# Half of the normalisation of x moves from VectorE to ScalarE in the key pass of a linear attention

### What does this kernel compute?

```python
x = x + involution(_gn(x))     # block 0: weights per pixel from two 1x1 and one 3x3 convolution
x = x + attention(_gn(x))      # block 1

def _gn(v, G=32, eps=1e-5):
    g = v.reshape(B_, G, C_ // G, H_, W_)
    return ((g - mean(g)) / sqrt(var(g) + eps)).reshape(v.shape)

# block 1, 8 heads
q = softplus(proj(Wq, bq));  k = softplus(proj(Wk, bk));  v = proj(Wv, bv)
kv = einsum('bpmn,bpcn->bpmc', k, v)
norm = 1.0 / einsum('bpnc,bpc->bpn', q, sum(k, axis=-1) + EPS)
out = einsum('bpnm,bpmc,bpn->bpcn', q, kv, norm)
```

### Which lines change?

`xs` gets four buffers, which lie in `xn`, the tile that the involution used for its normalised rows and that is free by then; its former place in the arena is left unused. The second half of the channels (h = 1) is normalised by ScalarE, with an Identity activation that has the scale and the shift per partition. It does so three pairs ahead: pairs 0 to 2 before its loop, and pair u + 3 behind its work on pair u. VectorE keeps the first half, two pairs ahead. Each half has a semaphore of its own, and the rounding waits for both. ScalarE waits for the end of the involution before it writes the first buffers.

```diff
@@ -74,6 +74,7 @@
 
 Y_SLOTS = 4
 X_SLOTS = XT_SLOTS = 4
+XS_SLOTS = 4
 K_SLOTS = 2
 
 
@@ -177,7 +178,8 @@
             return arena[:, at[0] - n:at[0]]
 
 
-        xs = piece(2 * HALVES * 2 * P).rearrange("p (s t h n) -> p s t h n", s=2, t=2, h=HALVES)
+        xs = xn[:, :, :, :, :].rearrange("p s h r c -> p (s h r c)").rearrange("p (s t h n) -> p s t h n", s=XS_SLOTS, t=2, h=HALVES)
+        piece(2 * HALVES * 2 * P)
         k_act = piece(2 * 2 * CH).rearrange("p (s n) -> p s n", s=2)
         k_sb = piece(K_SLOTS * 2 * CH).rearrange("p (s t m) -> p s t m", s=K_SLOTS, t=2)
         k_parts = piece(2 * 2 * CH).bitcast(FP16).rearrange("p (s n t m) -> p s n t m", s=2, n=2, t=2)
@@ -277,7 +279,7 @@
         wq_stored = sem("wq_stored")
         parts_stored = [sem(f"parts_stored{n}") for n in range(X_SLOTS)]
         q_loaded = [sem("q_loaded0"), sem("q_loaded1")]
-        x_scaled = sem("x_scaled")
+        x_scaled = [sem(f"x_scaled{h}") for h in range(HALVES)]
         x_high = sem("x_high")
         xs_ready = sem("xs_ready")
         kz_mm = sem("kz_mm")
@@ -433,7 +435,7 @@
 
                     pool.wait_ge(x_high, u + 1)
                     nc.gpsimd.tensor_tensor(x_parts[:, u % X_SLOTS, 1, :, :, :].rearrange("p t h m -> p (t h m)"),
-                                            xs[:, u % 2, :, :, :].rearrange("p t h m -> p (t h m)"),
+                                            xs[:, u % XS_SLOTS, :, :, :].rearrange("p t h m -> p (t h m)"),
                                             x_parts[:, u % X_SLOTS, 0, :, :, :].rearrange("p t h m -> p (t h m)"),
                                             ALU.subtract).then_inc(xs_ready, 1)
 
@@ -605,6 +607,14 @@
                 sum_x1(NB - 1)
                 gn_guess(1)
 
+                def scale_x(u):
+
+                    if u >= XS_SLOTS:
+
+                        act.wait_ge(xs_ready, u - XS_SLOTS + 1)
+                    nc.scalar.activation(xs[:, u % XS_SLOTS, :, 1, :], X[:, 1, bass.ds(u * 2 * COLS, 2 * COLS)].rearrange("p (t m) -> p t m", t=2),
+                                         ACT.Identity, bias=gn_shift[:, 1:2], scale=gn_rstd[:, 1:2]).then_inc(x_scaled[1], 1)
+
                 def k_step(u, par):
 
                     k = k_sb[:, u % K_SLOTS, :, :].rearrange("p t m -> p (t m)")
@@ -630,8 +640,15 @@
                     nc.scalar.activation(k_parts[:, par, 0, :, :], ps[:, K_BANK + par, :].rearrange("p (t m) -> p t m", t=2), ACT.Identity,
                                          scale=w_scale[:, UP_K:UP_K + 1]).then_inc(k_high, 1)
 
+                act.wait_ge(gn_ready, 2)
+                act.wait_ge(inv_ready, ROWS)
+                act.wait_ge(x1_done, PAIRS)
+                for u in range(3):
+                    scale_x(u)
                 for u in range(PAIRS):
                     k_step(u, u % 2)
+                    if u + 3 < PAIRS:
+                        scale_x(u + 3)
                 k_high_out(PAIRS - 1, 1)
 
                 def q_log(t, par):
@@ -942,26 +959,25 @@
                     for slot in range(XT_SLOTS):
                         nc.vector.memset(xt_parts[:, slot, n, :, :, P:XT_READ].rearrange("p t h m -> p (t h) m"), value)
 
-                def scale_x(u, par):
-
-                    if u >= 2:
-
-                        dve.wait_ge(xs_ready, u - 1)
+                def scale_x(u):
+
+                    if u >= XS_SLOTS:
+
+                        dve.wait_ge(xs_ready, u - XS_SLOTS + 1)
+                    nc.vector.tensor_scalar(xs[:, u % XS_SLOTS, :, 0, :], X[:, 0, bass.ds(u * 2 * COLS, 2 * COLS)].rearrange("p (t m) -> p t m", t=2),
+                                            gn_rstd[:, 0:1], gn_shift[:, 0:1], ALU.mult, ALU.add).then_inc(x_scaled[0], 1)
+
+                def round_x(u):
+
                     for h in range(HALVES):
-                        ins = nc.vector.tensor_scalar(xs[:, par, :, h, :], X[:, h, bass.ds(u * 2 * COLS, 2 * COLS)].rearrange("p (t m) -> p t m", t=2),
-                                                      gn_rstd[:, h:h + 1], gn_shift[:, h:h + 1], ALU.mult, ALU.add)
-                    ins.then_inc(x_scaled, 1)
-
-                def round_x(u, par):
-
-                    dve.wait_ge(x_scaled, u + 1)
+                        dve.wait_ge(x_scaled[h], u + 1)
                     if u >= X_SLOTS:
 
                         dve.wait_ge(kz_mm, u - X_SLOTS + 1)
                         dve.wait_ge(xt_turned[u % XT_SLOTS], 16 * (u // X_SLOTS))
                         dve.wait_ge(parts_stored[u % X_SLOTS], 16 * (u // X_SLOTS))
                     nc.vector.tensor_copy(x_parts[:, u % X_SLOTS, 0, :, :, :].rearrange("p t h m -> p (t h m)"),
-                                          xs[:, par, :, :, :].rearrange("p t h m -> p (t h m)")).then_inc(x_high, 1)
+                                          xs[:, u % XS_SLOTS, :, :, :].rearrange("p t h m -> p (t h m)")).then_inc(x_high, 1)
 
                 def k_bias(u, par):
 
@@ -987,15 +1003,15 @@
 
                 dve.drain()
                 for u in range(2):
-                    scale_x(u, u)
-                    round_x(u, u)
+                    scale_x(u)
+                    round_x(u)
                 for u in range(PAIRS + 2):
                     if u + 2 < PAIRS:
-                        scale_x(u + 2, u % 2)
+                        scale_x(u + 2)
                     if u < PAIRS:
                         k_bias(u, u % 2)
                     if u + 2 < PAIRS:
-                        round_x(u + 2, u % 2)
+                        round_x(u + 2)
                     if 1 <= u <= PAIRS:
                         k_sum(u - 1, 1 - u % 2)
                     if u >= 2:
```

### What does the profiler show before the change?

The page is one execution under the profiler, slowest core; times in us unless marked ns, Lnnn a source line. Parts: engine busy times, 40 slices in busy tenths (PEclk is TensorE's granted clock), DMA queues, the critical chain, the costliest instruction groups (busy, mean ns, idle before and its releaser), DMA issues.

```text
span 800.5 us, 15319 instructions; the slowest of 8 cores (794.7 to 800.5 us)
## 1 busy us (share of the span) xinstructions
PE 713.3 (89%) x5740; PEld 589.8 (74%) x5740; DVE 672.3 (84%) x924; ACT 545.8 (68%) x1125; POOL 465.7 (58%) x272
## 2 busy tenths in 40 slices
PE   1007899999999999999986999999999999999997
PEld 0004799999999999999974777777777677777775
DVE  5776799999999999999997999999998355555555
ACT  0001477777666667677653888888888899999994
POOL 0500599999999999999972444444332344445443
PEclk9656999999999999999998999999999999999999
DMA  8990000000000000000004877877879365655653
GB/s 235 328 321 34 2 1 2 2 1 2 1 2 1 1 2 1 2 1 1 2 1 106 165 184 187 182 183 183 185 184 208 110 210 183 212 192 204 211 197 119
DMA packets 109680, 86.97 MB, mean 109 GB/s; under 512 B 70692, under 2 KB 87976, under 8 KB 109608
## 3 DMA queue, kind: packets, MB, share of 16 engines
q1 hardware_dynamic: 109608, 86.01, 38.4%
HBM read 35.39 MB, written 33.82 MB: 86 GB/s over the span
## 4 chain that ended last, share of the span: by engine, by line
PE 63%; DVE 22%; issue 5%; SPq 4%; DMA 3%; ACT 1%; DVEq 1%; POOLq 0%; ACTq 0%
PE ps L1219 17%; PE ps L1330 10%; PE ps L1184 8%; PE ps L1379 7%; PE ps L1213 6%; DVE arena L972 5%; DVE arena L951 5%; DVE ps L979 5%; PE ps L1129 4%; SPq L343 4%; PE ps L1169 3%; PE ps L1391 3%; DMA X<-x_in 3%; DVE arena L963 3%; DVE arena L876 2%
## 5 line engine op out<-in xcount | busy, mean ns | idle before, releaser
L876 DVE TENSOR_TENSOR arena<-ps,arena 128x1536 f32<-128x1536 f32 (+1 forms) x192 | 296.2, 1573 | 10.9 <-PE ps L1213 6.1
L422 POOL TENSOR_TENSOR place<-arena 128x1536 f32<-128x1536 f32 x32 | 111.0, 3468 | 61.0 <-DVE arena L876 61.0
L435 POOL TENSOR_TENSOR arena<-arena 128x512 f16<-128x512 f32 x64 | 74.5, 1164 | 122.2 <-DVE arena L963 122.2
L445 POOL TENSOR_TENSOR arena<-arena 128x512 f32<-128x512 f32 x64 | 81.2, 1268 | 98.7 <-ACT arena L661 98.7
L1219 PE MATMUL ps<-consts,arena 128*128 128x128 f32 x896 | 116.2, 278 | 1.6 <-DVE arena L876 1.1
L422 POOL TENSOR_TENSOR arena<-arena 128x1536 f32<-128x1536 f32 x31 | 107.7, 3476 | 9.4 <-DVE arena L876 9.3
L1219 PEld LDWEIGHTS ps<-consts,arena 128*128 128x128 f32 x896 | 100.9, 143 | 15.0 <-issue 12.8
L1310 PE MATMUL ps<-arena 128*128 128x258 f16 x768 | 96.0, 274 | 6.9 <-DVE arena L985 1.2
L1299 PE MATMUL ps<-wk_parts,arena 128*128 128x256 f16 x768 | 94.2, 272 | 3.7 <-POOL arena L435 3.7
L1310 PEld LDWEIGHTS ps<-arena 128*128 128x128 f16 x768 | 69.0, 96 | 33.7 <-DVE arena L985 23.0
L1330 PE MATMUL ps<-arena,place 128*128 128x512 f16 x384 | 88.4, 379 | 0.0
(11 more groups left out here) (152 smaller groups left out, 1362.1 us busy)
## 6 DMA issues: line engine op xcount, KB each, us to landing
x_store<-arena SPq DMA_DIRECT2D x64, 256.0 KB, 2.5
arena<-x_store SPq DMA_DIRECT2D x64, 256.0 KB, 3.0
out_dram<-X SPq DMA_DIRECT2D x31, 512.0 KB, 3.0
X<-x_in SPq DMA_DIRECT2D x13, 1024.0 KB, 23.6
X<-x_in SPq DMA_DIRECT2D x6, 512.0 KB, 16.4
arena<-arena SPq DMA_TRANSPOSE x64, 3.1
consts<-consts_in SPq DMA_DIRECT2D x1, 616.0 KB
out_dram<-X SPq DMA_DIRECT2D x2, 256.0 KB, 2.1
```

Of the source, the lines that this page charges most:

```text
L422: nc.gpsimd.tensor_tensor(total, prod[:, rows, 0:KW, :], prod[:, rows, 2 * KW:TAPS, :], ALU.add).then_inc(sum_two, 1)
L435: nc.gpsimd.tensor_tensor(x_parts[:, u % X_SLOTS, 1, :, :, :].rearrange("p t h m -> p (t h m)"), xs[:, u % 2, :, :, :].rearrange("p t h m ...
L445: nc.gpsimd.tensor_tensor(q_sb[:, par, h, :], q_sb[:, par, h, :], q_act[:, par, h, :], ALU.add).then_inc(q_ready, 1)
L876: return nc.vector.tensor_tensor(prod[:, r:r + 2, tap:tap + taps, :].rearrange("p r k (g c) -> p r k g c", c=GC), weight[:, :, weights_at: ...
```

### What were the times without the change?

| | |
|---|---|
| time, median of 3 | 802.86 us (800.84 to 802.88) |
| the profiled execution | 802.45 us, span of its slowest core 800.5 us |
| spans of the 8 cores | 794.7 to 800.5 us, granted clock 0.961 to 0.995 |
| busy over the span: PE, DVE, ACT, POOL | 89%, 84%, 68%, 58% |
| key pass | from about 430 to 618 us of the span |
| DMA, mean over the span | 109 GB/s; packets of 86.97 MB |

### Faster or slower?

Slower: a run takes 0.63% more time than it did.

The changed kernel took 806.8 us (median of 6, 806.33 to 808.41), the kernel before 802.39 us in the same comparison (median of 6). The ratio is 1.0063, 95% interval 1.0052 to 1.0074: slower by 4 to 5 us, where 791 us was forecast. The profiled execution's slowest core spans 806.4 us.

The account below looks back on a forecast made before the run. The prediction took ScalarE's load as the key pass's new limit, at 2.70 us a pair against 2.90: 0.20 us over about 60 pairs, 12 us saved, giving 791 us, from 784.5 to 798, with faster at 0.9.

Parts of the forecast that it names:

- ScalarE is the new limit, nearer its lower figure: Key pass: with the added operation ScalarE's work, 2.68 to 2.83 us a pair, sets the pace; taken as 2.70.
- ScalarE's longer round: Key pass, slower side: it delays the sum of k on top of late DMA transfers; 2.94 us, 805 us; slower 0.05.
- the DMA traffic is the danger: Key pass: transposes and stores, 0.80 of DMA time, may land late and hold the fp16 rounding; 805 us; slower 0.05.
- The size of ScalarE's operation: ScalarE's added normalisation in the key pass: 0.32 us, half of a 128x512 operation of 0.63, at most 0.467.
- its 2.36 us for ScalarE's four old operations: ScalarE's own work per pair before the change: the 2.90 us pitch less its 0.54 us wait for VectorE.
- TensorE's share: Key pass: TensorE needs 2.54 us a pair, once its 0.36 us wait for the low part of k is taken off.
- the forecast's low end: 784.5 us, from a pitch of 2.60 us a pair in the key pass, close to VectorE's own work of 2.58.
- VectorE was the pace before: Key pass before the change: VectorE sets the pace, busy 40.00 us of 40, at 2.90 us a pair.
- The work taken from VectorE: Key pass: one of VectorE's two normalisations, 0.32 us a pair, goes, leaving it 2.58 us of 2.90.

### Why was the prediction wrong?

**The cause of the loss is a ring of waits between ScalarE and VectorE, which one more pair of lead opens.** The forecast was 791 us, from 802.9; measured were 806.8 us, against 802.4 before. The prediction compared what each engine has to do for a pair of image rows and took the largest sum as the pitch, the time from one pair to the next. In the changed kernel none of those sums was the pace. The pitch was 2.99 us a pair (2.90 before), with VectorE idle for 0.32 us of it ahead of its rounding of x. ScalarE's normalised half stands behind Ln in ScalarE's list; the rounding waits for that half; VectorE's sum of k and the low part of k stand behind the rounding in VectorE's list; and ScalarE's rounding of k waits for the sum and the next Ln for the low part. Once round, this takes 2.99 us and has to be run through for every pair. With ScalarE one pair further ahead, or with the rounding behind VectorE's work on k, the lists let the same chain span two pairs, and it no longer binds. With nothing changed but ScalarE four pairs ahead in place of three, the kernel took 794.6 us (ratio to before 0.9907, 95% interval 0.9875 to 0.9940) at a pitch of 2.76 us. With ScalarE three ahead and VectorE's rounding moved behind its work on k, it came to a ratio of 0.9888 (0.9850 to 0.9926), also at 2.76. Two cuts of the ring at different places give the same pitch.

**The step that failed: "ScalarE is the new limit, nearer its lower figure".** The largest load gave 2.70 us a pair, and the wait of the rounding for ScalarE's half was put at nothing; it made the pitch 2.99 us. "Three pairs ahead" was not weighed against the lists. VectorE rounds pair u + 3 right behind the bias of pair u + 1. ScalarE makes its half of pair u + 3 behind Ln of pair u, and at the moment when VectorE has the bias of pair u + 1 done, ScalarE has only come to just that. In the trace the half ends at 505.66 us and the rounding starts at 505.75. From the end of VectorE's low part of k, for which Ln waits, VectorE has 0.99 us of work before it needs the half, and with ScalarE's Ln and half in the way the rounding starts only after 1.31 us: the difference is the idle 0.32 us. The lead of three is used up by VectorE's own lead of two and by the softplus that trails the bias by one pair; no slack is left. The prediction named ScalarE's longer round as able to delay the sum of k, but only on top of late DMA transfers, and gave all of slower 0.05. Its figure for that case, 805 us, lies near the 806.8 measured, but by a mechanism that did not act.

**That the DMA traffic is the danger: wrong.** The DMA share fell from 0.80 to 0.78 in the changed kernel, and with VectorE's rounding moved behind its work on k it read 1.02 over 40 us at a pitch of 2.76, shorter than before.

**The size of ScalarE's operation: too small.** The prediction halved a 128x512 operation of 0.63 us and got 0.32, with 0.47 as its upper bound. It took 0.586 us and held the engine for 0.49. What was left out is the part that doesn't shrink with the tile, an estimated 368 ns of the 586 (from 804 ns for the same operation on 128x512). Nearly half of it are the scale and the shift per partition, which cost 173 ns at 128x512 (804 ns with them, 631 without) and 180 to 185 at 128x256. Both prices for 128x512 could be read in the trace of the kernel before (805 and 630 ns). With a constant scale and no bias the same operation took 0.40 us. The total missed by less, 2.76 us against 2.70 and inside its own 2.68 to 2.83: its 2.36 us for ScalarE's four old operations counted Ln at its full 0.59, where with an operation right behind it Ln holds the engine for 0.52. The Trainium skill, in "ScalarE: Activation LUTs", section "What ACT_TABLE_LOAD costs", prices an activation at 186 ns plus 0.833 ns for each element of a partition, 93 ns more for each pointer operand, and has neighbours overlap by 93 ns; by it an estimate for this one is 186 + 213 + 186 = 585 ns, and it holds the engine for 492. The traces agree: 586 ns, 0.49 us, and 401 to 406 ns without the operands, where the estimate by the same figures is 399.

**TensorE's share was too low as well, at no cost here.** The prediction left TensorE 2.54 us a pair. In the kernel with the shorter operation and four pairs of lead TensorE had no listed gap left at 2.64, and no kernel reached the pitch of 2.60 us that the forecast's low end stood for.

**What the size alone was worth.** With the ring open ScalarE is the limit as foreseen, but at 2.76 us and not at 2.70: 0.14 us a pair over 60 pairs is 8.4 us, and 0.93% of 802, or 7.5 us, were measured. So of the 16 us between the forecast of 791 and the measured 806.8, some 12 are the ring (806.8 against 794.6), and the other 3.6 are the size of the operation (0.06 us over 60 pairs). That ScalarE's load sets the 2.76 was tested by making only its operation shorter, with a constant scale and no bias, which leaves the normalisation of that half out of the result: the kernel four pairs ahead fell to 785.6 us at 2.64, and the kernel three pairs ahead to 796.7 us at 2.81, exactly by the 0.18 us that the operation had lost, with the ring closed still.

**What held.** VectorE was the pace before, busy for 40.00 us of 40, and the buffers are harmless: with the four buffers alone the ratio was 1.0008 (0.9993 to 1.0023). The load that ScalarE takes on is harmless by itself too: the kernel before with the same operation added, unread, had a ratio of 1.0001 (0.9985 to 1.0017). The work taken from VectorE was real, 40.00 us busy of 40 fell to 35.81. It came back as waiting.

**How the profile showed it.** The gap of 0.32 us ahead of the rounding recurs in every pair, and its row names "issue" and no engine; the rounding waits on five semaphores. Only the times tell: the end of ScalarE's half lies 0.09 us before the rounding's start in the changed kernel, and again in the run with the shorter operation. The Trainium skill, in "Perfetto Trace Analysis", section "Optimization Strategy", says that a gap which repeats on the engine that should be saturated can mean too little memory for the next tile, by its buffer counts. Here the gap repeats with four buffers and goes away with the same four buffers at another lead, so it was the order of the work.

**What stays open.** Ln waits both for ScalarE's own list and for VectorE's low part. The chain of waits follows ScalarE's rounding of k, but Ln starts 0.71 us behind that, 0.57 when the ring is open, and 0.10 us after the low part ends. So the low part is the later of the two; through ScalarE's rounding alone the ring would take an estimated 2.99 - 0.14 = 2.85 us. No run parted these two branches; both pass through the rounding of x. What sets the last pitch of 2.64 us, TensorE or VectorE, was not tested either; the start times point to TensorE.

### What carries over to other kernels?

When work moves to another engine, add up the loads, and then also walk the ring: write down both engines' lists for one round and check, for each wait, that the producer's operation stands a full round ahead of the consumer's. "Three ahead" counts from the producer's own place in its list, and an engine that trails the consumer by a stage has spent part of it. A moved operation is priced with its fixed part and its operands per partition; halving a larger one without them gave 0.32 us for 0.49.

### What did the runs show of the hardware?

A busy reading near the whole window is not proof that an engine is the limit. ScalarE read 39.24 us of 40 at a pitch of 2.99 us, 39.56 at 2.76 with one more pair of lead, and 39.31 at 2.90 in the kernel before with the same operation added, unread, though the same five operations fit in 2.76. The listed durations hide part of it. With the ring open Ln starts 0.10 us before the listed end of the operation ahead of it (502.44 against 501.87 + 0.67). With the ring closed it is released 0.14 us later, and of that only 0.02 us show as idle time (507.53 against 506.82 + 0.69). TensorE read 40.00 of 40 at 2.76 as well as at 2.64. The Trainium skill, in "Perfetto Trace Analysis", section "Identifying the Most-Contended Engine", takes occupancy on ScalarE as a fair measure of how close it is to its limit; here 98% stood beside a pitch that was 8% too long (2.99 against 2.76), and the measurement decides.
